# Five attribute products in eight formed early, where six in eight were, in a graph network kernel

## The diff under test

Of every eight pairs, 2, 5 and 7 are now late, where of every four the last was: 130 early pairs and 78 late ones, where there were 156 and 52. The ring of loaded products in the gated pass has five slots of 512 KB, where it had six. The loads and the attributes are issued in the order of the pairs. The sums computed are the same.

```diff
-EARLY = 3 * PAIRS // 4
+EARLY = 5 * PAIRS // 8
+LATE_OF_8 = (2, 5, 7)
+EARLY_OF_8 = (0, 1, 3, 4, 6)
...
     def is_late(pair):
-        return pair % 4 == 3
+        return pair % 8 in LATE_OF_8
 
     def early_number(pair):
-        return 3 * (pair // 4) + pair % 4
+        return 5 * (pair // 8) + EARLY_OF_8.index(pair % 8)
+
+    def order_of_late(pair):
+        return 3 * (pair // 8) + LATE_OF_8.index(pair % 8)
 
     def late_pair(o):
-        return 4 * o + 3
+        return 8 * (o // 3) + LATE_OF_8[o % 3]
...
-        ES = 6
+        ES = 5
...
             def late_number(n):
-                return 2 * (n // GE) + n % 2
+                return 2 * order_of_late(n // 2) + n % 2
...
-                    pairs = [p for p in range(PAIRS) if not is_late(p)]
-                    for q in range(ES, EARLY):
-                        o = q // 3 + 2
-                        if q % 3 == 0 and o < LATE:
-                            sp.wait_ge(g.pre_ready.sem, g.pre_ready.at(2 * (o - ER) + 2))
-                            attributes_in(sp, eaT, o, late_pair(o))
-                        sp.wait_ge(g.msg_done.sem, g.msg_done.at(2 * (2 * pairs[q - ES] + 1) + 2))
-                        early_products_in(q)
+                    for pair in range(PAIRS):
+                        if is_late(pair):
+                            o = order_of_late(pair) + ER
+                            if o < LATE:
+                                sp.wait_ge(g.pre_ready.sem, g.pre_ready.at(2 * (o - ER) + 2))
+                                attributes_in(sp, eaT, o, late_pair(o))
+                        else:
+                            q = early_number(pair) + ES
+                            if q < EARLY:
+                                sp.wait_ge(g.msg_done.sem, g.msg_done.at(2 * (2 * pair + 1) + 2))
+                                early_products_in(q)
...
-                            attribute_products(pe, w1g, eaT, n // GE, j, g.pre_ready)
+                            attribute_products(pe, w1g, eaT, order_of_late(n // 2), j, g.pre_ready)
...
                         if o >= ER:
-                            dve.wait_ge(g.msg_done.sem, g.msg_done.at(2 * (n - 2 * GE + 1)))
+                            freed = 2 * late_pair((o - ER) // 2) + o % 2
+                            dve.wait_ge(g.msg_done.sem, g.msg_done.at(2 * freed + 2))
```

## What the kernel has to compute

```python
def _L1_gnn_ref(x, edge_src, edge_dst, edge_val, weight):      # the weighted sum pass
    msgs = x[edge_src] * edge_val[:, None]
    agg = jax.ops.segment_sum(msgs, edge_dst, num_segments=x.shape[0])
    return agg @ weight
...
def _L3_gnn_ref(x, edge_index, edge_attr, W1, b1, W2, b2, Wg, bg, gamma, beta):   # the gated pass
    src, dst = (edge_index[0], edge_index[1])
    ei = jnp.concatenate([x[src], edge_attr], axis=-1)         # 256 + 64 columns
    core = jnp.maximum(ei @ W1 + b1, 0.0) @ W2 + b2
    gate = jax.nn.sigmoid(ei @ Wg + bg)
    agg = jax.ops.segment_sum(gate * core, dst, num_segments=x.shape[0])
    ...
```

## Where the time went without the edit

| | us |
|---|---|
| median of 3 runs | 4545.54 (4533.57 to 4554.28) |
| the profiled execution, its own time | 4555.97 |
| its span in the profile | 4554.2 |
| weighted sum pass, 1400 to 2060: busy PE / DVE / ACT / POOL | 472.06 / 280.44 / 157.79 / 388.51 of 660 |
| its granted clock, DMA share | 0.82, 0.68 (221 GB/s) |
| gated pass, 3440 to 4185: busy PE / DVE / ACT / POOL | 719.04 / 548.43 / 460.75 / 583.95 of 745 |
| its granted clock, DMA share | 0.99, 1.04 (257 GB/s) |

### Its profile

How to read it: one execution, slowest core, us unless ns; L and a number is a source line. 1 busy time by engine, 2 the same in 40 slices (tenths; PEclk the granted TensorE clock), 3 DMA queues, 4 the chain that set the end, 5 groups by cost and what they waited for, 6 DMA issues and landing times. The chain is left out here.

```text
span 4554.2 us, 63030 instructions
## 1 busy us (share of the span) xinstructions
PE 3389.9 (74%) x18888; PEld 2721.0 (60%) x18888; DVE 2038.6 (45%) x5783; ACT 1545.1 (34%) x4091; POOL 2320.3 (51%) x2298
## 2 busy tenths in 40 slices
PE   4777777723295767774577199998878999998796
PEld 3555555412064555553466199998436888887696
DVE  4565545650044444442312311114445777777523
ACT  3454545410032222221311122222125666665432
POOL 3454545447504655564466543442336787775153
PEclk7787888756597887786788599999789999999698
DMA  6765556200004766671354377874549999997476
GB/s 187 214 166 141 154 139 156 67 1 24 0 19 160 233 218 215 224 230 41 102 164 151 106 242 246 248 233 155 153 151 248 259 263 261 258 259 186 135 212 207
DMA packets 491982, 777.53 MB, mean 171 GB/s; under 512 B 154329, under 2 KB 296994, under 8 KB 491394
## 3 DMA queue, kind: packets, MB, share of 16 engines
q1 hardware_dynamic: 359986, 498.14, 34.8%
q0 software_dynamic: 122608, 266.94, 23.9%
q10 hardware_dynamic: 9056, 8.43, 0.6%
HBM read 599.88 MB, written 173.38 MB: 170 GB/s over the span
## 5 line engine op out<-in xcount | busy, mean ns | idle before, releaser
L875 POOL DMA_INDIRECT sum_rows<-t_row,src_i x416 | 394.2, 948 | 426.1 <-POOLq L2144 165.0
L875 POOL DMA_INDIRECT ag_rows<-t_att,src_i x416 | 400.3, 962 | 392.9 <-DVE ag_msg L986 273.9
L1746 POOL DMA_INDIRECT eg_early<-t_edge,src_i x312 | 486.5, 1559 | 179.7 <-DMA eg_early<-t_pre 91.5
L286 POOL DMA_INDIRECT t_cells<-times_seen,cell x416 | 404.1, 972 | 264.2 <-issue 126.8
L1066 PE MATMUL ps<-featT,ag_msg 128*128 128x128 f32 x1664 | 370.0, 357 | 123.7 <-issue 118.7
L1794 PE MATMUL ps<-eg_w,eg_rT 128*128 128x256 f32 x1664 | 435.4, 384 | 0.0
L1066 PEld LDWEIGHTS ps<-featT,ag_msg 128*128 128x128 f32 x1664 | 278.7, 238 | 230.1 <-issue 195.1
L1473 PE MATMUL ps<-cv_cells,cv_high 128*128 128x384 f32 (+2 forms) x1200 | 323.0, 350 | 94.3 <-DMA cv_cells<-t_cells 94.3
L972 DVE TENSOR_TENSOR att_sums<-att_sums,ps 128x384 f32 x416 | 228.4, 549 | 330.6 <-remote 180.4
L1114 PE MATMUL ps<-sum_w1g,sum_eaT 64*128 64x256 f32 x1248 | 221.1, 482 | 205.7 <-ACT sum_kept L1158 120.0
L1177 DVE TENSOR_TENSOR featT<-featT,ps 128x256 f32 x416 | 175.1, 421 | 379.8 <-remote 197.2
(11 more groups left out here) (446 smaller groups left out, 6754.3 us busy)
## 6 DMA issues: line engine op xcount, KB each, us to landing
cv_cells<-t_cells SPq DMA_DIRECT2D x225, 384.0 KB
t_pre<-sum_kept SPq DMA_DIRECT2D x156, 512.0 KB
eg_early<-t_pre SPq DMA_DIRECT2D x156, 512.0 KB
t_cells<-zeros SPq DMA_DIRECT2D x21, 1664.0 KB
cv_cells<-t_cells SPq DMA_DIRECT2D x75, 448.0 KB
xn<-in_L_ffn_W SPq DMA_DIRECT2D x57, 512.0 KB
xn<-in_L_ffn_expert_w SPq DMA_DIRECT2D x110, 256.0 KB
ag_trow<-t_dst SPq DMA_DIRECT2D x104, 256.0 KB
```

What stands on the lines that cost most here:

```text
L286: nc.gpsimd.indirect_dma_start(out=t_cells, out_offset=bass.IndirectOffsetOnAxis(ap=cell[:, c:c + 1], axis=0), in_=times_seen[:, c:c + 1], ...
L875: nc.gpsimd.indirect_dma_start(out=rows[:, j, :], out_offset=None, in_=table, in_offset=bass.IndirectOffsetOnAxis(ap=src_i[:, n:n + 1], ax ...
L1746: nc.gpsimd.indirect_dma_start(out=early[:, q % ES, n % 2, :], out_offset=None, in_=t_edge, in_offset=bass.IndirectOffsetOnAxis(ap=src_i[: ...
```

## Expected

It took the ring of four kept tiles to pace the sum pass, and TensorE (97% busy) and DMA to be full in the gated pass. Sum: 4545.5 - 56 + 18, about 4508 us, between 4465 and 4550.

## Timing with the edit

The edit hardly moved the run time (-0.39%).

The change makes the kernel a little faster: 4526.71 us median (4513.95 to 4543.97) against 4545.92 us (4532.6 to 4556.49), 18 runs each. The ratio is 0.9961, 95% interval 0.995 to 0.9973, which is 18 us less (12 to 23). The forecast was 37 us less.

What follows compares the result with a forecast made beforehand.

Steps and rivals of the forecast that it cites:

- the weighted sum pass would give 56 us: Weighted sum pass: 21 us from 26 freed pairs plus 35 us from a kept-tile ring that falls behind less often.
- the gated pass take back 18 us: Gated pass: 34 us of added TensorE work, less 16 us of TensorE's waits given back.
- term of 35 us: Sum pass: with a sixth fewer stores, TensorE's 120.0 us of waits for copies shrink by a quarter to a third.
- the copy's round trip: Sum pass: ScalarE's copy no longer stands between two sums, 0.8 us for each of 26 pairs, 21 us.
- 34 us of new TensorE work: Gated pass: products of 26 more pairs are formed here, about 1.3 us each with a small gap.
- 16 us out of the 40.0 us: Gated pass: fewer loads and accumulating gathers give back part of TensorE's waits at the turning of the stored products.
- The ring of five: Gated pass: the ring of loaded products still spans eight pairs, so it costs nothing.
- The way to the other side: Stores land one by one, sum pass gives only 21 us, gated pass pays 34 us: 4558 us; slower had chance 0.10.

Runs made afterwards that it cites:

- the gated half alone: Against the kernel before: sum pass still forms six pairs in eight, gated pass loads five of them, ring of five; 4516.49 against 4504.72 us, ratio 1.0028.

## Looking back

### Why the prediction had the direction right and the size wrong

The prediction said 37 us less, of which the weighted sum pass would give 56 us and the gated pass take back 18 us. Measured: 18 us less (interval 12 to 23), about 30 us given and 6 to 13 us taken. The 0.39% lie in "within 0.5%", to which the prediction gave 0.27; it held a gain of over 0.5% for likelier (0.63). The step that failed is its term of 35 us for a ring of kept tiles that falls behind less often.

**The sum pass, where it failed.** The prediction read ScalarE's 258.0 us of waits without a named releaser as waits for stores, in a ring of four kept tiles that falls behind, and took 35 us for a ring that would fall behind less often with a sixth fewer stores. The ring never was the limit. In the trace before, a copy that had waited 6.69 us began at 1702.62. Its slot's store had landed 17 us before; what it waited for were TensorE's signals for the products, at 1701.12 and 1702.54, 3 to 5 us after the trace records them as run. Of the pass's 155 copies behind the first, 146 began within 0.15 us after such a signal, and none within 5 us after the last recorded landing of its slot's store. A ring of eight instead of four left the time where it was (ratio 0.9983, 0.9952 to 1.0014). And after the change TensorE's waits for the copies were 132.6 us, where they had been 120.0: none of the 35 us came.

**What a freed pair is worth.** The prediction estimated 0.8 us for each of 26 pairs, 21 us, for the copy's round trip. The pass gave 25.8 us in the trace and about 30 us by the runs, 1.0 to 1.15 us a pair. The size was near by luck, the reason was not right: leaving out all 130 copies and stores, with the products still formed, brought only 13 us, and leaving out the 130 products as well another 15 us. Why the first 26 pairs were worth so much more apiece was not settled. TensorE's busy time fell by 34.5 us with them, but the pass doesn't follow that time: without the copies and stores TensorE was busy for 54.5 us more and the pass was 16.1 us shorter.

**The main cause of the outcome.** The kernel got only 18 us faster because no copy waited for the ring that was to give 35 us, and the rest of what a sixth of the attribute work brings is about half of what all of it is worth. With no attribute product, copy or store left in the pass it still took 604.7 us, where it took 659.8 before the change and 634.0 after; the whole kernel was then only 46 us faster than before. Beside the 13 us that the smaller gated share costs in it, all the attribute work of the sum pass is worth about 59 us. The prediction took 56 us for the first sixth of it. What remains shows in GpSimd, which gathers the rows: its gathers and the gaps between them take about the same time before and after (493 and 497 us), and to them come its waits for TensorE to free rows of the gather ring, 155.2 us before, 124.5 after and 93.1 with no attribute work at all. In that last run most of them follow stretches of some 6 us in which no result comes from TensorE and towards whose end its granted clock falls from 1.00 to 0.50. With the products formed and only the copies and stores left out such long stretches are rare, yet GpSimd waited 109.1 us; what makes it wait there stays open. The return also shrinks: 25.8 us for the first 26 pairs, 17.4 us for the next 26, 12 us for the 104 that are left, each from single traces.

**The gated pass.** The prediction had 34 us of new TensorE work, less 16 us out of the 40.0 us for which TensorE waited there. The traces have 30.0 us of work and 23.6 us less idle time; with the gated half alone, on another chip, 32.0 and 19.7 us, and 13 us (5 to 21) of the kernel's time. The mechanism held and the interval includes the 18 us; by the medians the term was 5 to 12 us too high, because nearly all of TensorE's idle time within the pass came back. (Of the 40.0 us, 17 were a wait before the first product, which stayed.) That can happen only once: the idle time stood at 25.1 us and is at 1.5 us.

**The ring of five.** The prediction said that the gated pass's ring of loaded products, five slots where there were six, still spans eight pairs and costs nothing. That was not tried alone. TensorE is busy for 99.8% of the pass with it, so at most 1.5 us of idle time can be laid to it.

**The way to the other side.** The prediction's slow case, 4558 us, had the stores land one by one in the ring of kept tiles; it rested on the same ring and fell with it.

### What to carry to other kernels

A wait with no named releaser is not a wait for the likeliest suspect: look up when each thing it waits for arrived, and in the case of a ring, whether doubling it changes anything, before giving it a share of the gain. Before taking a gain out of a pass, find out what the pass would take with the whole activity removed; here a sixth of the work brought about half of that, not nearly all of it. And moving work into a pass whose main engine is nearly full is cheap only until its idle time is used up, or a ring there becomes too short: the next step of the same size, with four pairs in eight formed early, cost the gated pass 81 us where this one cost 6 to 13.

### What the runs showed of the hardware

TensorE's completion signals came late, and in some places in bunches, near a drop of the granted clock from 1.00 to 0.50. Such a stretch without results, some 5 us long, is called a hold here. In the kernel before, signals came 3 to 5 us after the trace records the products as run, 1.42 us apart where 0.04 us is usual; in the run without attribute products six of them came within 0.30 us (1702.00 to 1702.30), though one chunk's products take TensorE about 0.45 us. A like rhythm is in the attention pass of the kernel before, where the program has no attribute products and no such stores: the clock drops 32 times between 300 and 800 us, and VectorE waits up to 7.2 us with no named releaser. By TensorE's rows, which are idle before the drop, the drop doesn't start the hold; whether the hold makes the clock drop or both follow from one cause was not settled. More TensorE work went with fewer drops (25 instead of 40) and a longer pass, and the full gated pass had no drops. Nor does every drop come with a hold: with the products formed but no copies and stores, 6 of 44 drops fell in a stretch in which VectorE stood still for over 3 us, and with four pairs in eight formed early 2 of 46.

Two chips ran the same kernel before at 4546 and 4505 us, 0.9% apart, more than twice the effect measured here; so the size of an effect is taken from ratios to the kernel before on the same chip.
